# Layer norm statistics of most token tiles computed by ScalarE in two passes instead of by VectorE's statistics instructions

### What does this kernel compute?

```python
def _layernorm(x, axis=-1, eps=1e-05):
    m = jnp.mean(x, axis=axis, keepdims=True)
    v = jnp.var(x, axis=axis, keepdims=True)
    return (x - m) / jnp.sqrt(v + eps)
...
    # in _L0_xattn_ref(h, adj_raw, ...)
    topk_vals = jax.lax.top_k(sim, k)[0]
    threshold = topk_vals[:, :, -1:]
    sparse_mask = (sim >= threshold).astype(sim.dtype)
    A_learned = jax.nn.sigmoid(sim) * sparse_mask
    A_learned = (A_learned + jnp.swapaxes(A_learned, -1, -2)) * 0.5
    gamma = jax.nn.sigmoid(gamma_raw)
    return (1.0 - gamma) * adj_raw + gamma * A_learned
...
    x = x + _L0_xattn_ref(ctx_512, _layernorm(x, axis=-1), ...)
    x = x + _L0_ffn_ref(_layernorm(x, axis=-1), ...)
```

### Which lines change?

ScalarE computes the sum of each row with a Copy that accumulates, and the sum of squared deviations with a Square whose bias is the negated mean, for six tiles of x and the first six tiles of the new x. GpSimd turns sums into means and variances. VectorE keeps its statistics for tiles 0 and 1 of x and for the last batch's new x. The normalization moves from round 8 to the last round. ln3, which the passes write, is not otherwise used in this stage.

```diff
@@ -115,6 +115,9 @@
         m8 = sb("m8", [P, 2, 8])
         spare = sb("spare", [P, 1])
         stats = sb("stats", [P, T, 6])
+        sums = sb("sums", [P, T])
+        sqs = sb("sqs", [P, T])
+        nmean = sb("nmean", [P, T])
         mv = sb("mv", [P, T, 2])
         rstd = sb("rstd", [P, T])
         veps = sb("veps", [P, T])
@@ -191,7 +194,7 @@
         names = """x_in0 x_in1 ctx_in w0_in gam_in router_in rope_k_in wkr_in w1q_in kcq_in wo_in kckv_in
             gate_in up_in down_in zero_out ident_ok masks_ok kvr_ok ctxT_ps ctxT_ok g_ps g_ok uT_ps uT_ok
             sim_ps sim_ok sig_ok kvrT_ps kvrT_ok a_ps a_ok wkr_zero wrT_ps wrT_ok fold_ps fold_ok woT_ps woT_ok m_ps m_ok
-            gam_ok adj_ok adjT_ps stat_ok base_ok x1_ok stat1_ok rstd_ok ln_ok
+            gam_ok adj_ok adjT_ps stat_ok xsum_ok xmean_ok xsq_ok x1sum_ok x1mean_ok x1sq_ok base_ok x1_ok stat1_ok rstd_ok ln_ok
             lnT_ps lnT_ok logit_ps route_ok onehot_ok rank_ps pos_ok slot_ok scat_out
             xs_in0 xs_in1 xs_in2 xsT_ps xsT_ok gate_ps up_ps silu_ok hid_ok hidT_ps hidT_ok y_ps ys_ok wst_ok ys_out0 ys_out1
             yg_in0 yg_in1 yg_in2 yg_in3 yg_in4 yg_in5 yg_in6 yg_in7 rope_q_in stat2_ok rstd2_ok ln2_ok ln2T_ps ln2T_ok
@@ -361,18 +364,35 @@
 
             def base(b):
                 for t in (2 * b, 2 * b + 1):
-                    pool.wait_ge(S["stat_ok"], t + 1)
+                    if b == 0:
+                        pool.wait_ge(S["stat_ok"], t + 1)
                     link(pool, "pool_step", n, inv_std(t))
                     link(pool, "pool_step", n, pool.tensor_scalar(ln_sb[:, t, :], x_sb[:, t, :], mv[:, t, 0:1],
                                                                   rstd[:, t:t + 1], ALU.subtract, ALU.mult))
                     link(pool, "pool_step", n, pool.tensor_scalar(ln_sb[:, t, :], ln_sb[:, t, :], gam[:, 2:3], None, ALU.mult))
                     pool.tensor_tensor(x_sb[:, t, :], x_sb[:, t, :], ln_sb[:, t, :], ALU.add).then_inc(S["base_ok"], 1)
 
+            def means(t, k, summed, count, done):
+                tk = slice(t, t + k)
+                pool.wait_ge(S[summed], count)
+                pool.tensor_scalar(nmean[:, tk], sums[:, tk], -1.0 / D, None, ALU.mult).then_inc(S[done], 1)
+                pool.tensor_scalar(mv[:, tk, 0], sums[:, tk], 1.0 / D, None, ALU.mult)
+
+            def variances(t, k, squared, count):
+                tk = slice(t, t + k)
+                pool.wait_ge(S[squared], count)
+                link(pool, "pool_step", n, pool.tensor_scalar(mv[:, tk, 1], sqs[:, tk], 1.0 / D, None, ALU.mult))
+
             base(0)
+            means(2, T - 2, "xsum_ok", T - 2, "xmean_ok")
+            variances(2, T - 2, "xsq_ok", T - 2)
             for b in range(B):
                 if b + 1 < B:
                     base(b + 1)
-                pool.wait_ge(S["stat1_ok"], 2 * b + 2)
+                    means(2 * b, 2, "x1sum_ok", 2 * b + 2, "x1mean_ok")
+                    variances(2 * b, 2, "x1sq_ok", 2 * b + 2)
+                else:
+                    pool.wait_ge(S["stat1_ok"], 2)
                 inv_std(2 * b, 2).then_inc(S["rstd_ok"], 1)
 
             pool.wait_ge(S["zero_out"], 16)
@@ -435,6 +455,23 @@
             act.wait_ge(S["sim_ok"], T)
             for b in range(B):
                 act.activation(sig[:, 2 * b:2 * b + 2, :], sim[:, 2 * b:2 * b + 2, :], ACT.Sigmoid).then_inc(S["sig_ok"], 1)
+            for t in range(2, T):
+                act.wait_ge(S[f"x_in{t // 4}"], 16)
+                act.activation(ln3[:, t, :], x_sb[:, t, :], ACT.Copy, accum_out=sums[:, t:t + 1]).then_inc(S["xsum_ok"], 1)
+            act.wait_ge(S["xmean_ok"], 1)
+            for t in range(2, T):
+                act.activation(ln3[:, t, :], x_sb[:, t, :], ACT.Square, bias=nmean[:, t:t + 1], accum_out=sqs[:, t:t + 1])\
+                   .then_inc(S["xsq_ok"], 1)
+
+            def second_moments(b):
+                for t in (2 * b, 2 * b + 1):
+                    act.wait_ge(S["x1_ok"], t + 1)
+                    act.activation(ln3[:, t, :], x_sb[:, t, :], ACT.Copy, accum_out=sums[:, t:t + 1]).then_inc(S["x1sum_ok"], 1)
+                act.wait_ge(S["x1mean_ok"], b + 1)
+                for t in (2 * b, 2 * b + 1):
+                    act.activation(ln3[:, t, :], x_sb[:, t, :], ACT.Square, bias=nmean[:, t:t + 1], accum_out=sqs[:, t:t + 1])\
+                       .then_inc(S["x1sq_ok"], 1)
+
             act.wait_ge(S["kvrT_ps"], 1)
             for i in range(2):
                 for rows in (LO, HI):
@@ -474,6 +511,7 @@
                         act.wait_ge(S["m_ps"], i + 1)
                         act.copy(m_all[:, i, :], ps[7][:, 0:D]).then_inc(S["m_ok"], 1)
                 if b:
+                    second_moments(b - 1)
                     router(b - 1)
             router(B - 1)
 
@@ -635,9 +673,8 @@
                 link(dve, "dve_step", n, dve.bn_stats(stats[:, t, :], x_sb[:, t, :]))
                 dve.bn_aggr(mv[:, t, :], stats[:, t, :]).then_inc(S[done], 1)
 
-            for t in range(T):
-                if t % 4 == 0:
-                    dve.wait_ge(S[f"x_in{t // 4}"], 16)
+            dve.wait_ge(S["x_in0"], 16)
+            for t in range(2):
                 moments(t, "stat_ok")
 
             def top_k(b):
@@ -665,7 +702,7 @@
 
                     if b and r == 5:
                         new_x(b - 1)
-                    if b and r == 8:
+                    if b and r == ROUNDS - 1:
                         normalize(b - 1)
                 dve.wait_ge(S["sig_ok"], b + 1)
                 for i in range(2):
@@ -688,7 +725,7 @@
                     t = 2 * b + i
                     dve.scalar_tensor_tensor(out=x_sb[:, t, :], in0=asum[:, i, :], scalar=gam[:, 3:4],
                                              in1=x_sb[:, t, :], op0=ALU.mult, op1=ALU.add).then_inc(S["x1_ok"], 1)
-                for i in range(2):
+                for i in range(2 if b == B - 1 else 0):
                     t = 2 * b + i
                     dve.wait_ge(S["x1_ok"], t + 1)
                     moments(t, "stat1_ok")
```

### Where does the old version spend its time?

One profiled execution on the slowest core, in us unless ns is written; L12 is line 12 of the kernel. 1 busy time (PEld: TensorE's weight loads), 2 busy tenths in 40 slices (PEclk: granted clock), 3 DMA queues, 4 the chain that ended last, 5 costly groups with the idle time before them and its releaser, 6 DMA issues.

```text
span 509.1 us, 7802 instructions
## 1 busy us (share of the span) xinstructions
PE 417.9 (82%) x2562; PEld 284.1 (56%) x2566; DVE 341.2 (67%) x854; ACT 249.0 (49%) x653; POOL 152.2 (30%) x246
## 2 busy tenths in 40 slices
PE   5788843139999970589989999999999998889984
PEld 2476533113444430466767777777777776666742
DVE  3999996314544521737766888888888885558875
ACT  4456611102322230026845666666666666568774
POOL 6946520320000003654332333333333331101100
PEclk9999965559999996599999999999999999999989
DMA  7982759520111112440000000000000000000001
GB/s 216 329 216 80 265 193 364 200 93 22 42 41 43 33 42 83 146 153 2 0 1 2 0 2 1 2 0 1 1 1 1 1 1 1 2 0 1 22 22 41
DMA packets 33607, 33.96 MB, mean 67 GB/s; under 512 B 10784, under 2 KB 28448, under 8 KB 33312
## 3 DMA queue, kind: packets, MB, share of 16 engines
q1 hardware_dynamic: 32800, 31.37, 19.5%
q0 software_dynamic: 768, 2.10, 1.3%
HBM read 28.22 MB, written 5.24 MB: 66 GB/s over the span
## 4 chain that ended last, share of the span: by engine, by line
PE 65%; DVE 19%; POOL 4%; issue 4%; ACT 3%; DMA 2%; SPq 2%; DVEq 0%; ACTq 0%; POOLq 0%
PE psum L1184 16%; PE psum L1120 12%; PE psum L1207 7%; PE psum L1196 6%; PE psum L1217 6%; DVE big L661 5%; PE psum L1229 5%; PE psum L1255 5%; DVE m L654 5%; PE psum L1323 2%; SPq L302 2%; POOL big L388 2%; DVE big L833 1%; POOL moe_in L381 1%; PE psum L1142 1%
## 5 line engine op out<-in xcount | busy, mean ns | idle before, releaser
L1184 PE MATMUL psum<-lnT,a_all 128*128 128x256 f32 x384 | 93.9, 395 | 3.5 <-DVE big L833 2.8
L833 DVE TENSOR_TENSOR big<-psum,big 128x768 f32<-128x768 f32 x64 | 58.3, 952 | 42.4 <-PE psum L1184 38.3
L1184 PEld LDWEIGHTS psum<-lnT,a_all 128*128 128x128 f32 x384 | 72.0, 194 | 24.4 <-issue 12.7
L398 POOL TENSOR_TENSOR big<-big 64x512 f32<-64x512 f32 x32 | 40.5, 1264 | 126.4 <-DVE big L833 126.4
L538 ACT ACTIVATE ln_sb<-psum,nmax 128x256 f32<-128x256 f32 x128 | 60.2, 481 | 17.4 <-DVE nmax L841 17.4
L850 DVE TENSOR_SCALAR ln_sb<-ln_sb,rsum 128x256 f32<-128x256 f32 x128 | 62.3, 546 | 1.1
L550 ACT COPY big<-psum 128x512 f32<-128x512 f32 x64 | 34.5, 589 | 47.8 <-PE psum L1217 47.8
L841 DVE TENSOR_REDUCE nmax<-psum 128x2 f32<-128x512 f32 x64 | 41.2, 686 | 11.2 <-PE psum L1207 10.9
L1120 PE MATMUL psum<-big,lnT 128*64 x96 | 45.6, 619 | 0.0
L399 POOL TENSOR_TENSOR big<-big 64x512 f32<-64x512 f32 x32 | 40.6, 1269 | 1.9
L1207 PE MATMUL psum<-kvrT,big 64*128 64x256 f32 x256 | 37.2, 410 | 0.5 <-ACT big L529 0.5
(11 more groups left out here) (191 smaller groups left out, 786.6 us busy)
## 6 DMA issues: line engine op xcount, KB each, us to landing
big<-in_L_ffn_gate_w_dram SPq DMA_DIRECT2D x1, 4096.0 KB, 15.2
big<-in_L_ffn_up_w_dram SPq DMA_DIRECT2D x1, 4096.0 KB, 14.3
big<-in_L_ffn_down_w_dram SPq DMA_DIRECT2D x2, 2048.0 KB, 8.6
big<-in_L_xattn_Wq_dram SPq DMA_DIRECT2D x1, 2048.0 KB, 11.7
big<-in_L_xattn_Wo_dram SPq DMA_DIRECT2D x1, 2048.0 KB, 10.7
big<-in_L_xattn_w_kc_q_dram SPq DMA_DIRECT2D x1, 1536.0 KB, 16.4
moe_in<-zero SPq DMA_DIRECT2D x1, 1536.0 KB, 6.7
ln_sb<-moe_in SPq DMA_DIRECT2D x12, 128.0 KB, 2.1
```

The source lines that it names most:

```text
L833: ins = dve.tensor_tensor(prod[:, s % 2, at, :], q, tab.rearrange("p (j n) -> p j n", j=3), ALU.mult)
L1184: mm = pe.matmul(ps[j // 2][:, (j % 2) * N:(j % 2 + 1) * N], a_all[:, p, c, at:at + P], lnT[:, c, b * N:(b + 1) * N], start=(c == 0), stop ...
```

### How fast was the old version?

| what | value |
|---|---|
| time, median of 3 runs | 512.48 us (511.88 to 513.05) |
| the profiled execution's own time | 510.91 us |
| its span | 509.1 us |
| mean granted TensorE clock | 0.925 |
| busy share of TensorE's matmuls | 82% |
| busy share of VectorE | 67% |
| busy share of ScalarE | 49% |
| busy share of GpSimd | 30% |

### What happened to the run time?

The edit cost 3.0% of the run time.

| | kernel before | changed kernel |
|---|---|---|
| time, median | 512.58 us | 527.5 us (527.02 to 529.03) |
| ratio | 1 | 1.0297, 95% interval 1.0273 to 1.0322 |
| span of the profiled execution | 509.1 us | 525.3 us |
| first issue of the scatter to the experts | 96.24 us | 112.20 us |

The kernel became 3.0% slower (14.0 to 16.5 us by the interval). Both profiles show where: the scatter that ends the top-k stage is issued at 96.24 us before and at 112.20 us after, 15.96 us later, and the spans differ by 16.2 us. What follows the scatter takes the same time to 0.3 us.

What follows compares the result with a forecast made beforehand. VectorE was taken to bound the top-k stage; waits of some 13.7 and 4 us against 3.8 us saved were given as net 14.8 us, so 512.5 + 14.8 = 527.3 us; predicted 527.5 us, range 520 to 534.

Steps and rivals of the forecast that it cites:

- the first delay: Batch 1, top-k stage: VectorE asks for rstd near 41.2 us, gets it at 54.9 and stands still some 13.7 us.
- the second wait: Batch 2, top-k stage: second moments of batch 1 come at 76.6 us, some 4 us after VectorE wants them.
- VectorE bounds the stage, and of its savings only 3.8 us lie on the path: Top-k stage, first 85 us: twelve of sixteen tile statistics leave VectorE; about 3.2 us plus 0.6 us at the start gained.
- Twelve passes and a wait for the means cost ScalarE 5.9 us ahead of the kvrT copies: ScalarE before TensorE's first query-weight product at 27.49 us: twelve activations of 0.481 us and a wait, about 5.9 us.
- ScalarE ends batch 1 near 51.3 us, rstd comes at 54.9: ScalarE's copies slide from 45.4 to near 51.3 us; second moments of batch 0 then take about 3.6 us.
- The likeliest case: The 527.5 us forecast; a lower granted clock in TensorE's new pause stood outside it, pushing the time toward 533 us.
- For the third batch's residual nothing is waited for, and what follows the stage only shifts: Batch 2 of the residuals has no wait; scatter and experts follow the stage's end, 14.8 us later.

### Why the time came out as predicted, and which steps failed

The kernel takes 527.5 us in place of 512.58, the time that was predicted. The mechanism was right in the main: new passes stand on ScalarE ahead of what other engines wait for. Two of its steps failed, with errors that partly cancel: the first delay was taken 1.4 us too long, as one wait where there were two, and the second wait 3.7 us too short. That the time came out within 0.2 us is luck.

The main cause of the outcome is the place of the new passes in ScalarE's program. The second moments of a batch's residual were put behind the copies for that batch's whole share of weights, and the passes over x ahead of the copies that TensorE's first weight product waits for. VectorE saved 3.9 us and stood still for 20.0 us. Moved between the query weights and the pairs' weights, with all work left on the same engines, the second moments came early enough: the two waits for the inverse deviation (rstd) fell from 7.30 and 7.74 us to 1.20 and 0.94 us, and the kernel took 516.72 us. With the statistics of x put back on VectorE as well, it took 510.64 us, 0.3% below the kernel before (0.03 to 0.5%).

Point by point:

- *VectorE bounds the stage, and of its savings only 3.8 us lie on the path.* It held. The first MAX8 moved by 0.6 us, the three batches gained 1.08 us each, 3.9 us in all. Of the 0.6 us, 0.3 were left at 25 us; against that, two normalizations ran 0.4 us shorter each, which the prediction had not counted.
- *Twelve passes and a wait for the means cost ScalarE 5.9 us ahead of the kvrT copies.* It held: TensorE's first weight product moved from 27.49 to 33.27 us, by 5.8. The price of a pass was taken from an activation with an accumulator, 0.481 us; here six Copies took 2.5 us, the wait for the means 0.4 us and six Squares 3.0 us.
- *ScalarE ends batch 1 near 51.3 us, rstd comes at 54.9.* It came 1.1 us earlier, at 53.8; ScalarE's last copy ended at 50.14. The first six query-weight copies ran closer together than before, 24 products in 6.02 us in place of 7.08; why, no run here tells. It is not the later start: with the residuals' statistics back on VectorE they began at 33.29 us too and took 7.04 us.
- *VectorE asks near 41.2 us and stands still for 13.7 us.* This step failed. The prediction followed only the wait for rstd. TensorE runs its first adjacency transposition behind the first six query weights, so it slid along with them and VectorE waited 5.0 us for it, then 7.3 us for rstd, which it asked for at 46.5 us: 12.3 us in two waits. With the residuals' statistics back on VectorE, only the first of them was left (6.0 us there) and the kernel took 518.63 us, so the passes over x cost by themselves what the prediction had seen as part of one long wait. The Trainium skill says on its page "PSUM — Partial Sum Buffer", in "Engine vs sequencer instructions", that the queues of ScalarE, VectorE and GpSimd are strictly first in, first out, and that TensorE's matmuls complete in program order. The trace agrees: the new x of batch 0 had been ready for 8.5 us, and ScalarE came to it only behind its last copy, at 50.04 us.
- *The second wait is some 4 us.* This term was too small: it was 7.74 us. The likeliest case had left TensorE's clock out, and only named it as a way upward. TensorE stood idle for 5.0 us from 49.7 us on, the granted clock fell from 1.00 (2.4 GHz) to 0.50 (1.2 GHz) and stayed there until 63 us, and the router and query weights behind the pause ran slow. With TensorE kept busy in its two pauses, by eleven spare products ahead of each router, the clock stayed at 1.00 through batch 2 of the weights, the wait was 4.38 us and the kernel took 524.36 us. So about 3.4 us of this wait came of the clock, and without its fall the forecast of 4 us was near. The Trainium skill, "TensorE: Matmul & The Clock Gate", "What's actually happening", has a gate that sets the clock by how busy TensorE has been of late, and by that rule spare products in a pause hold the clock up; the run agrees, with its 1.00.
- *For the third batch's residual nothing is waited for, and what follows the stage only shifts.* It held: the scatter moved by 15.96 us and the span by 16.2. The wait of 1.2 us for rstd in the last batch was there in the kernel before too.

The stage ended 15.96 us later in the profiled execution where 14.8 us were forecast, and the terms that the forecast named, 13.7 + 4 - 3.8, come to 13.9, so that 0.9 us of it stand without a term. The measured terms, 12.3 + 7.7 - 3.9, come to 16.1. The two profiled executions differ by as much, the medians of the times by 14.9 us, and it is the medians that were forecast.

### What carries over to other kernels?

Before work is moved to an engine with idle time, look for where in that engine's program it will stand: what it must be ready for (who asks, and when) and what it now stands in front of. The idle share of ScalarE was real, yet the passes cost 15 us in the wrong place, and 516.72 us against 527.5 us separate two kernels that differ in order alone. Follow every consumer of the delayed engine, not only the one that the change is about, and count the clock when the delay opens a pause in TensorE.

### What did the runs show of the hardware that was not expected?

- A pause of ScalarE's making was paid twice: 5.0 us without matmuls cost another 3.2 us (scatter at 112.20 against 109.0 us with spare products), since the clock stayed at 0.50 for about 10 us, well after the products had come back.
- Even 2.5 us of waiting with sparse products around it was followed by a granted clock of 0.50, at 47 to 50 us, when the second moments stood ahead of the pairs' copies.
- A Square with a bias per row and an accumulator took 0.49 us for 128x256 from on-chip memory and a plain Copy with an accumulator 0.40 us; each is followed by a read of the accumulator of 0.19 us, which overlaps by half, so a pass costs ScalarE 0.49 and 0.40 us from start to start. VectorE's two instructions for the same tile took about 0.53 us. The two passes together are dearer than what they replace.
- The number of table loads did not change: Copy, Square and Sigmoid ran without a further one (three loads of 1.28 us up to the experts in both kernels).
